# Two routings brought closer to their batches, the second one in pairs of batches

## The edit

In the first stage, the layer norm after attention is done for two batches at once (ring of four pairs) in place of four, and everything behind it comes two steps earlier; the distances and the choice are still made for four batches at once. In the second stage, the rows of tile 2 are loaded ahead of the 1 MB bias, VectorE waits for the bias only at the first tile's end, and the first three contexts of the third stage are loaded during the second. In the third stage, the experts' weights are issued three steps later, routing is done for two batches at once in place of four, its steps are placed elsewhere in the order of each engine, and the scatter comes 13 in place of 16 steps behind the load; the choice and the prefix product lie in different steps. The ring of row copies grows from 4 to 5, that of slots from 2 of four batches to 4 of two.

```diff
@@ -170,9 +170,10 @@
...
-    for ln, tag in ((ln1, "ln1"), (ln2, "ln2")):
-        ln.stat, ln.mv = sb(tag + "_stat", [P, 2, 6]), sb(tag + "_mv", [P, 2, MB, 2])
-        ln.v, ln.log, ln.r, ln.sq, ln.scale = (sb(f"{tag}_{n}", [P, 2, MB]) for n in ("v", "log", "r", "sq", "scale"))
+    for ln, tag, size in ((ln1, "ln1", (2, MB)), (ln2, "ln2", (4, 2))):
+        ln.ring, ln.group = size
+        ln.stat, ln.mv = sb(tag + "_stat", [P, 2, 6]), sb(tag + "_mv", [P, size[0], size[1], 2])
+        ln.v, ln.log, ln.r, ln.sq, ln.scale = (sb(f"{tag}_{n}", [P, size[0], size[1]]) for n in ("v", "log", "r", "sq", "scale"))
...
-    FIRST, LAST = -8, B + 18
+    FIRST, LAST, LAG = -8, B + 16, 7
...
-            if 0 <= t - 7 < B:
-                prepare(t - 7)
-            if (t - 13) % MB < 2 and 0 <= (t - 13) // MB < MACROS:
-                m, half = (t - 13) // MB, (t - 13) % MB
+            if 0 <= t - 5 < B:
+                prepare(t - 5)
+            if (t - 11) % MB < 2 and 0 <= (t - 11) // MB < MACROS:
+                m, half = (t - 11) // MB, (t - 11) % MB
...
-            if 0 <= t + 2 < B + 9:
+            if 0 <= t + 2 < B + LAG:
...
-            if (t - 5) % MB == 0 and 0 <= (t - 5) // MB < MACROS:
-                m = (t - 5) // MB
+            if (t - 3) % 2 == 0 and 0 <= (t - 3) // 2 < B // 2:
+                m = (t - 3) // 2
                 act.wait_ge(var2_ready, m + 1)
...
+                root(ln2.v[:, m % 4, :], ln2.log[:, m % 4, :], ln2.r[:, m % 4, :], -0.5, rooted2)
+            if (t - 9) % MB == 0 and 0 <= (t - 9) // MB < MACROS:
+                m = (t - 9) // MB
...
+            if (t - 10) % MB == 0 and 0 <= (t - 10) // MB < MACROS:
+                m = (t - 10) // MB
...
-            m, j = b // MB, b % MB
+            m, j = b // ln.group, b % ln.group
...
-            dve.wait_ge(done, MB * m + MB)
-            dve.tensor_scalar(ln.v[:, m % 2, :], ln.mv[:, m % 2, :, 1:2].rearrange("p j o -> p (j o)"), EPS, None, ALU.add).then_inc(ready, 1)
+            dve.wait_ge(done, ln.group * (m + 1))
+            dve.tensor_scalar(ln.v[:, m % ln.ring, :], ln.mv[:, m % ln.ring, :, 1:2].rearrange("p j o -> p (j o)"), EPS, None, ALU.add).then_inc(ready, 1)
...
-            if (t - 6) % MB == 0 and 0 <= (t - 6) // MB < MACROS:
-                m = (t - 6) // MB
+            if (t - 4) % 2 == 0 and 0 <= (t - 4) // 2 < B // 2:
+                m = (t - 4) // 2
+                macro, j = m // 2, m % 2 * 2
                 dve.wait_ge(rooted2, m + 1)
                 sharpen(ln2, m, 1.0)
-                chain.link(dve.tensor_tensor(ln2.sq[:, m % 2, :], ln2.scale[:, m % 2, :], ln2.scale[:, m % 2, :], ALU.mult))
-                chain.link(dve.scalar_tensor_tensor(out=x_sq[:, m % 2, :], in0=ln2.sq[:, m % 2, :], scalar=float(DIM),
-                                                    in1=ln2.mv[:, m % 2, :, 1:2].rearrange("p j o -> p (j o)"), op0=ALU.mult, op1=ALU.mult))
-            if 0 <= t - 6 < B:
-                normalise_out(t - 6)
+                chain.link(dve.tensor_tensor(ln2.sq[:, m % 4, :], ln2.scale[:, m % 4, :], ln2.scale[:, m % 4, :], ALU.mult))
+                chain.link(dve.scalar_tensor_tensor(out=x_sq[:, macro % 2, j:j + 2], in0=ln2.sq[:, m % 4, :], scalar=float(DIM),
+                                                    in1=ln2.mv[:, m % 4, :, 1:2].rearrange("p j o -> p (j o)"), op0=ALU.mult, op1=ALU.mult))
+            if 0 <= t - 4 < B:
+                normalise_out(t - 4)
+            if (t - 9) % MB == 0 and 0 <= (t - 9) // MB < MACROS:
+                distances((t - 9) // MB)
+            if (t - 10) % MB == 0 and 0 <= (t - 10) // MB < MACROS:
+                choose((t - 10) // MB)
             if (t - 11) % MB == 0 and 0 <= (t - 11) // MB < MACROS:
-                distances((t - 11) // MB)
-            if (t - 12) % MB == 0 and 0 <= (t - 12) // MB < MACROS:
-                choose((t - 12) // MB)
-            if (t - 13) % MB == 0 and 0 <= (t - 13) // MB < MACROS:
-                place((t - 13) // MB)
+                place((t - 11) // MB)
             if 0 <= t - 2 < B:
                 stats_out(t - 2)
-                if (t - 5) % MB == 0:
-                    variance(ln2, (t - 5) // MB, stat2_done, var2_ready)
+                if (t - 3) % 2 == 0:
+                    variance(ln2, (t - 3) // 2, stat2_done, var2_ready)
...
+            if i >= LAG:
+                pe.wait_ge(xs_ready, i - LAG + 1)
                 for k in range(CH):
-                    last = pe.transpose(t_ps[1][:, (CH + k) * P:(CH + k + 1) * P], xs[:, (i - 9) % XS, k * P:(k + 1) * P], K.ident[:, :])
+                    last = pe.transpose(t_ps[1][:, (CH + k) * P:(CH + k + 1) * P], xs[:, (i - LAG) % XS, k * P:(k + 1) * P], K.ident[:, :])
             last.then_inc(xq_done, 1)
 
         def logits(b):
...
-            if 0 <= t - 7 < B:
-                logits(t - 7)
-            if (t - 12) % MB == 0 and 0 <= (t - 12) // MB < MACROS:
-                prefix((t - 12) // MB)
+            if 0 <= t - 5 < B:
+                logits(t - 5)
+            if (t - 10) % MB == 0 and 0 <= (t - 10) // MB < MACROS:
+                prefix((t - 10) // MB)
...
@@ -769,8 +771,8 @@
             sp.dma_start(w_gu[:, t % WB, :], D.gate_up0[bass.ds(e, 1), :, :].squeeze(0)).then_inc(weights_in[t % WB], 16)
 
         load_rows(sp, 0)
+        load_rows(sp, 2)
         sp.dma_start(bias_2[:, :, :].rearrange("p e d -> p (e d)"), D.bias_20.partition_broadcast(P)).then_inc(bias_in, 16)
-        load_rows(sp, 2)
...
@@ -779,6 +781,8 @@
                 sp.dma_start(K.bias_kv[:, :], D.bias_kv.partition_broadcast(P)).then_inc(K.small_loaded, 16)
                 sp.dma_start(K.bias_o[:, :], D.bias_o.partition_broadcast(P)).then_inc(K.small_loaded, 16)
                 sp.dma_start(K.shared_down[:, :], D.shared_down).then_inc(K.small_loaded, 16)
+                for b in range(3):
+                    sp.dma_start(K.ctx_ring[:, b, :, :], D.ctx_t[b, :, :, :].rearrange("c p k -> p c k")).then_inc(K.small_loaded, 16)
...
-        dve.wait_ge(bias_in, 16)
...
@@ -841,6 +844,8 @@
             e = dve.value_load(table.expert[t:t + 1, 0:1], min_val=0, max_val=E0 - 1)
             dve.wait_ge(y_done, t + 1)
             wait(dve, y_out[t % YB], 16 * (t // YB))
+            if t == 0:
+                dve.wait_ge(bias_in, 16)
             dve.tensor_tensor(y[:, t % YB, :], y_ps[t % 2][:, :], bias_2[:, bass.ds(e, 1), :].squeeze(1), ALU.add).then_inc(y_ready, 1)
...
@@ -922,14 +927,14 @@
     def sem(name):
         return K.phase_sem("l1_" + name)
 
-    B, MB = BATCHES, 4
+    B, MB = BATCHES, 2
     MACROS = B // MB
     NB, NR = 2, 4
-    YIN, XTWO, KVS, XS, XC, KVR = 3, 8, 3, 9, 4, 2
+    YIN, XTWO, KVS, XS, XC, KVR = 3, 8, 3, 5, 5, 2
...
-    y_in, ctx_t = sb("y_in", [P, YIN, TOP0, DIM]), sb("ctx_t", [P, YIN, CH, P])
+    y_in, ctx_t = sb("y_in", [P, YIN, TOP0, DIM]), K.ctx_ring
...
-    slot_i, pad_i = sb("slot_i", [P, 2, MB, TOP1], I32), sb("pad_i", [P, E1], I32)
+    slot_i, pad_i = sb("slot_i", [P, 4, MB, TOP1], I32), sb("pad_i", [P, E1], I32)
...
-    LAST = B + 17
+    GATED = MB + 8
+    LAST = B + GATED + 3
...
@@ -985,24 +991,22 @@
         load_y(0)
         load_y(1)
         load_y(2)
-        load_ctx(0)
-        load_ctx(1)
         sp.dma_start(D.rows1[E1 * CAP:E1 * CAP + SPARE1 * P, :], D.pads1[E1 * P:(E1 + SPARE1) * P, :]).then_inc(padded, 16)
         for t in range(B + 4):
             if t + 3 < B:
                 load_y(t + 3)
-            if 2 <= t + 1 < B:
+            if YIN <= t + 1 < B:
                 load_ctx(t + 1)
-            if t >= B:
+            if not 0 <= t - 3 < B:
                 continue
-            for dst, src in W.pieces(t):
+            for dst, src in W.pieces(t - 3):
                 sp.dma_start(dst, src).then_inc(W.loaded, 16)
         pads(sp, range(0, E1, 2))
...
-                pool.indirect_dma_start(out=D.rows1, out_offset=at_rows(slot_i[:, m % 2, j, k:k + 1]), in_=copies[:, b % XC, k, :],
+                pool.indirect_dma_start(out=D.rows1, out_offset=at_rows(slot_i[:, m % 4, j, k:k + 1]), in_=copies[:, b % XC, k, :],
                                         in_offset=None).then_inc(scattered[b % XC], 16)
 
         for t in range(LAST):
-            if 0 <= t - 14 < B:
-                stamp(t - 14)
-            if 0 <= t - 16 < B:
-                scatter(t - 16)
+            if 0 <= t - 11 < B:
...
@@ -1094,29 +1098,29 @@
                 copy_xn_t(t - 4)
             if 0 <= t - 3 < B:
                 normalise_in(t - 3)
-            if t >= 8 and t % NB == 0 and t // NB - 4 < B // NB:
-                root(ln4, t // NB - 4, var4_ready, rooted4)
-            if 0 <= t - 4 < B:
-                copy_q(t - 4)
-            if 0 <= t - 10 < B:
-                copy_xs_t(t - 10)
-            if 0 <= t - 9 < B:
-                normalise_out(t - 9)
-            if 0 <= t - 5 < B:
-                copy_o(t - 5)
-            if 0 <= t - 14 < B:
-                copy_rows(t - 14)
```

(96 more changed lines are left out.)

6 lines of the change are left out of this document (removed).

## The program it belongs to

```python
def reference(x, ctx, ...):
    x = x + causal_attention(_layernorm(x), ctx, ctx)        # 16 heads, softmax, no weights
    x = x + experts0(_layernorm(x))                          # 8 experts, hidden 684, best 2 of each token by distance
    x = x + linear_attention(_layernorm(x), ctx, ctx)        # Q@Wq+bq, K@Wk+bk, V@Wv+bv; (q k^T / sqrt(d)) v, then Wo, bo
    x = x + experts1(_layernorm(x))                          # 16 experts, hidden 128, best 4 by softmax(x @ gate_w.T), and a shared one
    return x

# experts0
d2 = sum(xs * xs) + sum(centroid * centroid) - 2.0 * (xs @ centroid.T)
dist = sqrt(maximum(d2, 1e-12)); w, sel = top_k(dist, 2); w = softmax(w)
out += we[:, e:e + 1] * ((silu(xs @ Wg[e] + bg[e]) * (xs @ W1[e] + b1[e])) @ W2[e] + b2[e])
# experts1
probs = softmax(xf @ gate_w.T); top_w, top_idx = top_k(probs, 4); top_w = top_w / sum(top_w)
moe_out = einsum('td,te->td', silu(h1) * h3 @ w2, combine); shared = silu(xf @ sw1.T) * (xf @ sw3.T) @ sw2.T
```

## Baseline

| | |
|---|---|
| time, median of 3 runs | 1532.74 us (1532.08 to 1533.75) |
| time of the profiled execution | 1533.06 us |
| span of the profiled execution | 1531.2 us |
| busy: PE, PEld | 1322.6, 1065.7 us |
| busy: DVE, ACT, POOL | 772.0, 647.8, 601.3 us |
| mean granted TensorE clock | 0.937 of full speed |
| first stage (from the timeline) | 0 to about 354 us, TensorE idle from 345 to 360 |
| third stage (from the timeline) | about 913 to 1203 us, TensorE busy 2.75 of the 25 us from 1150 |

### Its profile

One profiled execution on the slowest core, in us unless ns is written; L12 is line 12 of the kernel. 1 busy time (PEld: TensorE's weight loads), 2 busy tenths in 40 slices (PEclk: granted clock), 3 DMA queues, 4 the chain that ended last, 5 costly groups with the idle time before them and its releaser, 6 DMA issues. The chain is left out here.

```text
span 1531.2 us, 33969 instructions
## 1 busy us (share of the span) xinstructions
PE 1322.6 (86%) x9028; PEld 1065.7 (70%) x9059; DVE 772.0 (50%) x2736; ACT 647.8 (42%) x2005; POOL 601.3 (39%) x805
## 2 busy tenths in 40 slices
PE   6888888843999999999999979989971499999976
PEld 2444444433999999999999965766660388888765
DVE  5656777650333333333333337777762155555568
ACT  5877788721222222222222213546562134334344
POOL 3335666652111111111111110056667355555678
PEclk9999999955999999999999999989985699999989
DMA  4223333226777877777777735345423455555487
GB/s 127 78 85 96 109 108 92 85 79 192 246 247 229 258 225 222 226 226 229 231 229 232 225 108 159 106 138 166 148 77 125 127 160 160 156 163 154 138 285 275
DMA packets 203959, 257.28 MB, mean 168 GB/s; under 512 B 108560, under 2 KB 172176, under 8 KB 194128
## 3 DMA queue, kind: packets, MB, share of 16 engines
q1 hardware_dynamic: 182608, 200.06, 42.9%
q0 software_dynamic: 19488, 53.34, 9.7%
q10 hardware_dynamic: 1680, 1.71, 0.4%
HBM read 197.50 MB, written 63.56 MB: 170 GB/s over the span
## 5 line engine op out<-in xcount | busy, mean ns | idle before, releaser
L799 POOL DMA_INDIRECT y_dram<-e_y,e_index x71 | 69.3, 976 | 454.6 <-DVE e_y L844 441.4
L886 PE MATMUL e_y_ps<-down_sb,e_hidden 128*128 x852 | 195.5, 379 | 0.0
L821 ACT ACTIVATE e_gate<-e_gate_ps,streamed_sb 128x128 f32<-128x128 f32 x284 | 80.9, 368 | 261.8 <-PE e_gate_ps L877 254.5
L1021 POOL DMA_INDIRECT rows_dram<-l_copies,l_slot_i x128 | 126.8, 991 | 152.4 <-DVE weights_sb L1209 117.4
L1374 POOL DMA_INDIRECT y_dram<-e_y,e_index x143 | 137.1, 959 | 117.4 <-DVE e_index L1403 109.1
L837 DVE SCALAR_TENSOR_TENSOR e_hidden<-e_up_ps,streamed_sb,e_gate 128x128 f32<-128x128 f32 x284 | 80.0, 344 | 195.4 <-PE e_up_ps L877 195.4
L877 PE MATMUL e_gate_ps<-e_rows_t,streamed_sb 128*128 128x128 f32 x1136 | 140.2, 277 | 37.7 <-DVE e_rows_t L849 37.7
L886 PEld LDWEIGHTS e_y_ps<-down_sb,e_hidden 128*128 128x128 f32 x852 | 156.4, 190 | 18.4
L877 PEld LDWEIGHTS e_gate_ps<-e_rows_t,streamed_sb 128*128 128x128 f32 x1136 | 139.3, 194 | 41.8 <-issue 36.2
L1448 PE MATMUL e_gu_ps<-gate_up_sb,e_rows_t 128*128 x572 | 152.5, 390 | 0.7 <-DVE e_hidden L1408 0.4
L337 ACT ACTIVATE probs_sb<-s_ps,row_neg_sb 128x128 f32<-128x128 f32 x512 | 149.3, 407 | 3.4 <-DVE row_neg_sb L414 3.3
(11 more groups left out here) (199 smaller groups left out, 2404.9 us busy)
## 6 DMA issues: line engine op xcount, KB each, us to landing
streamed_sb<-gate_up SPq DMA_DIRECT2D x71, 1393.5 KB, 11.7
e_rows<-rows_dram SPq DMA_DIRECT2D x143, 128.5 KB
c_y_in<-y_dram SPq DMA_DIRECT2D x32, 512.0 KB
e_rows<-rows_dram SPq DMA_DIRECT2D x560, 16.0 KB
l_y_in<-y_dram SPq DMA_DIRECT2D x32, 256.0 KB
down_sb<-down SPq DMA_DIRECT2D x32, 192.0 KB
x_in_sb<-x SPq DMA_DIRECT2D x32, 128.0 KB
ctx_t_sb<-ctx_t SPq DMA_DIRECT2D x32, 128.0 KB
```

Of the source, the lines that this page charges most:

```text
L799: pool.indirect_dma_start(out=D.y0, out_offset=at_rows(index[:, t % RB, :]), in_=y[:, t % YB, :], in_offset=None).then_inc(y_out[t % YB], 16)
L821: last = act.activation(gate[:, t % 2, c, :], gate_ps[:, c, :], ACT.Silu, bias=bias(t, c, slice(0, P)))
L886: last = pe.matmul(y_ps[t % 2][:, :], hidden[:, t % 2, c, :], W.down[:, bass.ds(e, 1), c, :].squeeze(1), start=(c == 0), stop=(c == NCH - 1))
L1021: pool.indirect_dma_start(out=D.rows1, out_offset=at_rows(slot_i[:, m % 2, j, k:k + 1]), in_=copies[:, b % XC, k, :], in_offset=None).then ...
```

## A guess before measuring

GpSimd's scatters were taken to set the third stage's end, and a row of scatters the first's. 32 + 2 + 9 - 2 + 1 = 42 us, less 4: 1532.7 - 38 = 1495 us, 8 times in 10 between 1481 and 1511.

## Measured

The edit saved 2.5% of the run time.

| | before | after |
|---|---|---|
| time, median of 4 runs each, same chip | 1532.41 us (1531.97 to 1533.75) | 1493.78 us (1491.96 to 1494.78) |
| time of the profiled execution | 1533.06 us | 1494.01 us |
| span of the profiled execution | 1531.2 us | 1492.2 us |
| busy PE, PEld | 1322.6, 1065.7 us | 1314.1, 1056.3 us |
| busy DVE, ACT, POOL | 772.0, 647.8, 601.3 us | 799.3, 652.0, 605.3 us |

The ratio is 0.9747, with a 95% interval of 0.9731 to 0.9763: 38.6 us less. VectorE is busy 27 us longer than before and TensorE's matmuls 8.5 us less, so most of the gain is idle time that is gone, and a part is TensorE running at a higher clock.

The account below looks back on a forecast made before the run.

Parts of the forecast that it names:

- the unbroken run of scatters: Third stage's end: GpSimd's scatters start at about 1115 us with ten batches, 54 us, in place of sixteen, 86; 32 us earlier.
- The step's length: Third stage, from batch 4 on: steps take 6.8 us in place of 7.3, as routing in pairs no longer halts TensorE.
- The forecast's 4 us less, for steps that wait for each other: Whole kernel: 4 us taken off the summed gain of 42 for what steps lose in waiting for each other.
- Contexts and later weights: 2 us of gain: Start of the third stage: contexts in place and weights later may give 2 us more.
- First stage: 9 us saved, less 2: First stage's end: about 16 scatters remain of 24, at 1.4 us, 9 us saved; small layer norm work may cost 2.
- the doubled norm work: First stage, attention steps: twice the small layer norm work may cost 2 us.
- Second stage: 1 us saved: Second stage's start: rows are there some 3 us before the bias, but the third tile's weights come no earlier: 1 us.
- The way to slower: VectorE, third stage: small routing operations stretch routed steps over 8.5 us, attention steps by 0.5; 1540 us; slower 0.04.

## Review

### Why the prediction was right in its sum and wrong in several of its terms

The forecast was 1495 us, 38 less than before; the measured median is 1493.78, a ratio of 0.9747 (0.9731 to 0.9763). The direction and the size were right, but two errors cancelled, one in the first two stages and one in the third; that the total came out so close is luck.

**Main cause of the gain.** The third stage, linear attention with the second routing, fell from 288.8 to 245.8 us (from its first operation to its last scatter), while the span of the whole fell by 39.0. Two parts of the change had to come together: the routing stands nearer to its batch, and the product that counts rows no longer follows directly on the choice of the experts in TensorE's order, so TensorE no longer halts for the choice. With the third stage's routing put back alone, the kernel took 1532.87 us (ratio 1.0003, 0.9991 to 1.0015). With pairs and short distance kept and only the old order around the choice put back, it took 1531.64 us (1.0006, 0.9990 to 1.0022): the order lost, all was lost. With the new order and pairs kept and the routing four steps farther from its batch, it took 1510.72 us (0.9865, 0.9843 to 0.9888), so four steps nearer are worth 16.6 us of the stage. Of the 43.0 us another 22.5 lie between that kernel and the one with the old routing, though its scatter stands even one step farther back than the old one: they are the order and the pairs together, and no run has the order alone with groups of four at the old distance. The last 3.9 are the early contexts and later weights. Groups of four in place of pairs, all else as changed, gave 1497.78 us (0.9767, 0.9739 to 0.9794) and a stage 5.0 us longer: in the new order the pairs are worth at most about that.

**What a halt costs.** More than its own length. In the kernel before, TensorE's granted clock (its share of full speed) falls from 1.00 to 0.50, from 2.4 to 1.2 GHz, for 3 to 7 us behind each halt of some 1.9 us in the steps; in the changed kernel it is 1.00 in all sixteen steps between the attention of batches 10 and 26. These steps are 14.9 us shorter in all: 9.2 us are idle time of TensorE that is gone, at the halts and among the logits just ahead of them, and 5.7 are matmuls that run faster, 98.8 us of them in place of 104.5. With the old order put back alone, the last run of scatters starts 37.5 us later in the stage: until then TensorE sits idle 29.2 us more, and it is busy 8.3 us more for the same matmuls, at a clock of 0.93 in place of 0.98.

**Third stage: the unbroken run of scatters.** The forecast said that scatters set the end, that the run would begin with batch 22 in place of 16, near 1115 us, and that ten batches would take 54 us in place of 86, a gain of 32. The mechanism was right, the batch exact. The run took 52.5 us in place of 86.8. One reading was slightly off: the run before wasn't without a break, GpSimd waited 2.95 us for the slots of batch 20 in it, so a batch takes 5.25 us and not the 5.4 of the forecast. Mis-sized was its start, 1109.13 us: measured from the stage's own start it came 194.3 us in, where it was 203.0 before.

**The step's length.** This is the term behind that start: the forecast took 6.8 us for a step in place of 7.3. Measured are 6.34 us between the attention of batches 10 and 26. The forecast had the reason, no more halts of TensorE, but sized it too small: its half us a step, 8 us in sixteen, is near the 9.2 us of idle time that went, and it had no term for the clock, which gave 5.7 more. TensorE had waited 14.9 us in eight halts for the picked experts and now waits 2.8 in four; the attention of batch 26 comes 18.8 us earlier in the stage, of which 5.0 are the contexts and later weights (by the kernel with the third stage's routing put back). The twice as many small operations cost less than was feared: VectorE is busy 27 us longer in the whole kernel, and groups of four, in the new order, brought the attention of batch 26 only 6.0 us sooner.

**The forecast's 4 us less, for steps that wait for each other.** Nothing like it is seen in the third stage, whose steps are shorter than forecast.

**Contexts and later weights: 2 us of gain.** They are worth 3.9 us where they act: with the routing as before, the third stage took 284.9 us in place of 288.8. But their loads seem to have a price in the second stage which the forecast didn't name: between tiles 4 and 5 it takes 12.0 us in place of 9.5, and 12.0 to 15.7 in all seven kernels with the early contexts, whose three loads stand ahead of the next weights. No run took the contexts alone away, so this is read from the traces and the order of the loads. The third stage starts 2.0 to 4.2 us later than before in the six kernels with the same first two stages, so little or nothing of the 3.9 is left.

**First stage: 9 us saved, less 2.** This step failed. The forecast counted scatters: 24 behind 319 us, and with everything two steps earlier 16. Sixteen it was, but they start only at 329.61 us: what the forecast missed is that the slots of the last batches come no earlier. GpSimd also adds the residual, in order behind its scatters. The groups of scatters that had moved forward now stand before the residual of the last batch, which went from 316.74 to 320.94 us though its input was only 0.7 us later, and the last slots from 336.80 to 337.56. (No run moved the residual ahead of the scatters, so that it holds the slots back is read from the trace.) The last scatter did come 3.7 us sooner, 349.70 for 353.44, but the second stage only 0.6: the barrier lies 9.4 us behind it in place of 6.3. Two loads of 1.4 MB of weights run beside the last scatters, and DMA is busy all the time from 350 to 355 us (share 1.01). With only one of them early, the barrier lay 6.1 us behind the last scatter, against 8.4 to 9.4 in the changed kernel and five variants with the same first stage, and the second stage began 1.9 to 4.1 us sooner than in these. For the doubled norm work the forecast had 2 us in the attention steps: the attention of the fourth batch from the end came 2.5 us later (ScalarE reads its output at 290.49 us, before at 288.01), that of the last 0.7 us.

**Second stage: 1 us saved.** The first transpose, released by the bias before, came 4.4 us earlier (370.74 to 366.34), and after four tiles 0.3 of it was left, which fits the reason forecast, that the third tile's weights come no earlier. Between tiles 4 and 5 another 2.5 were lost, as told above. At the start of the third stage the forecast had 8 us of gain (9 - 2 + 1); measured is a loss of 2.2.

**The sum.** Forecast: 8 by the third stage's start, 34 in it, 4 taken off: 38. Measured by the span: -2.2, then 43.0, then -1.8 in the two stages behind it, 39.0. Ten us too much ahead of the third stage stand against nine too few in it.

**The way to slower,** small routing operations that stretch each routed step to over 8.5 us and take the time to 1540, didn't happen: steps got shorter. But the danger was near, in another form: with the old order, pairs mean sixteen halts in place of eight, 37.2 us of TensorE's waiting and a lower clock behind half of those in the steps, steps of 7.94 us and a kernel no faster than before; with ScalarE's exponential left late besides, steps of 8.1 us and 1536.12 us (1.0036, 1.0022 to 1.0051).

### What to carry to other kernels

Where an engine must work off a queue at its own pace, count how many items are left when the steps that feed it end: each step by which the lag is cut takes one item off the tail, here 4.2 us a step (16.6 for four). Before halving a group whose parts go back and forth between engines, look at the order of each engine: a product that stands right behind the choice it needs costs a halt for each group, and twice as many groups mean twice as many halts, until other work is put between them. Price a halt of TensorE with the granted clock of the stretch behind it, not by its length alone. Moving work earlier helps only if nothing the last item needs stands behind it in the order of the same engine, and loads sent ahead of a barrier can lengthen it when it waits for other transfers, here by 2.3 to 3.3 us for one load of 1.4 MB.

### What the runs showed of the hardware

TensorE's granted clock falls behind its halts. In the third stage, from the end of the filling to the last attention, it is 1.00 throughout in the changed kernel, in the one with the routing four steps farther back and in the one with groups of four in the new order. Behind each of the five halts in the steps of the kernel before it is 0.50 for 3 to 7 us, and so it is for 3 to 4 us behind six of the eleven halts of 2.1 to 3.0 us in the steps of the kernel with pairs in the old order; behind the other five it stays at 1.00.

Indirect scatters of 128 rows run on GpSimd with the same pace in all kernels of this case: 0.96 or 0.97 us each (about 1.04 for the first of a batch) with 0.30 before it, 5.25 us for four with their stamp. GpSimd doesn't wait for the transfer: the median from issue to landing is 2.7 us in the third stage of the kernel before. That agrees with the Trainium skill, "Perfetto Trace Analysis", section "DMA Instruction — SWDGE (GPSIMD)", by which the profiled interval of such an instruction ends when its descriptors are made, not when the data has moved.

At the end of the first stage the same kind of scatter, issued from 344.5 to 350 us, lands only 8.2 to 8.9 us after issue in the kernel before, while the weights of two tiles are loaded; in the kernel that loads the weights of one tile only, two scatters behind 347 us land after 5.8 and 6.3. The changed kernel's trace has no landing for them. The barrier behind the stage comes late with them: from the last scatter to the first load of the next stage it is 3.7 us at the end of the third stage, where no such stream runs, and here 7.0 in the kernel before, 10.1 in the changed one and 6.8 with one tile's weights. The Trainium skill, "DMA: Bandwidth & Descriptors", section "Queues, rings and completion order", says that the increment of a DMA's semaphore lands only behind every earlier write of the same DMA engine, across its queues. The landing times fit that rule; they would fit a plain sharing of the engines as well, and no run here tells the two apart.
